# High and low parts for the GRU's update products, slot values on ScalarE, and a reordered program

## The diff under test

The folded GRU weights and the update columns are each kept as two fp32r parts, and each update product becomes three. The slot values are scaled by ScalarE, tile by tile. One of the two tiles of a normalisation goes to VectorE. GpSimd makes the routing masks and gates. The added experts of step 2 are summed in two chains. The last output is gated, transposed, added and stored in two pieces, after the sum of the other experts was added. The loads of the two GRU weights get a semaphore each, and the order of steps on all engines is changed.

```diff
-        gxw = sb("gxw", [P, G3 * D])
+        gxwh = sb("gxwh", [P, G3 * D], f32r)
+        gxwl = sb("gxwl", [P, G3 * D], f32r)
-        updT = sb("updT", [P, T])
+        kq1 = sb("kq1", [P, T])
...
             def value_gates():
                 act.wait_ge(vecA_ready, 1)
                 act.wait_ge(gxw_ps, 1)
-                act.activation(gxw[:, :], PS[:, 6, 0:G3 * D], ACT.Copy,
-                               scale=vec_a[:, R_IW:R_IW + 1]).then_inc(gxw_ready, 1)
+                act.activation(gxwh[:, :], PS[:, 6, 0:G3 * D], ACT.Copy,
+                               scale=vec_a[:, R_IW:R_IW + 1]).then_inc(gxw_high, 1)
...
+            def slot_values(s, i):
+                if i == 1:
+                    act.wait_ge(pn_ready, s // 2 + 1)
+                act.wait_ge(dve_done[s], DVE_AT["inv", i])
+                for t in range(MT * s, MT * s + MT):
+                    last = act.activation(pv[:, t, 0:D], pn_tok[:, t, :], ACT.Copy, scale=pv[:, t, D:D + 1])
+                last.then_inc(act_done[s], 1)
+
             def update_columns(s, i):
                 act.wait_ge(pe_done[s], PE_AT["update_columns", i])
-                act.activation(updT[:, cols(s)], SC(s)[:, 0:S], ACT.Copy).then_inc(act_done[s], 1)
+                act.activation(xh[:, cols(s)], SC(s)[:, 0:S], ACT.Copy).then_inc(act_done[s], 1)
...
+            def value_gates_low():
...
+                dve.scalar_tensor_tensor(gxwl[:, :], PS[:, 6, 0:G3 * D], vec_a[:, R_IW:R_IW + 1], gxwh[:, :].bitcast(f32),
+                                         ALU.mult, ALU.subtract).then_inc(gxw_ready, 1)
...
-            def slot_values(s, i):
-                if i == 1:
-                    dve.wait_ge(pn_ready, s // 2 + 1)
+            def row_inverse(s, i):
                 dve.wait_ge(act_done[s], ACT_AT["exps", i])
                 dve.reciprocal(pv[:, tiles(s), D], row_sum[:, tiles(s)]).then_inc(dve_done[s], 1)
-                dve.wait_ge(dve_done[s], DVE_AT["inv", i])
-                dve.tensor_tensor(pv[:, tiles(s), 0:D], pn_tok[:, tiles(s), :],
-                                  pv[:, tiles(s), D:D + 1].to_broadcast([P, MT, D]), ALU.mult).then_inc(dve_done[s], 1)
...
+            def update_low(s, i):
+                dve.wait_ge(act_done[s], ACT_AT["update_columns", i])
+                dve.tensor_tensor(xl[:, cols(s)], SC(s)[:, 0:S], xh[:, cols(s)].bitcast(f32), ALU.subtract).then_inc(dve_done[s], 1)
...
-            def normalise(s, k):
+            def normalise_odd(s, k):
+                t = MT * s + 1
                 dve.wait_ge(pool_done[s], POOL_AT["rstd", k])
-                norm(s, k)
+                dve.scalar_tensor_tensor(xn_tok[:, t, :], x_tok[:, t, :], mv[:, k, t, 0:1],
+                                         rs[:, k, t:t + 1].to_broadcast([P, D]), ALU.subtract, ALU.mult).then_inc(dve_done[s], 1)
...
+            def route_masks(s):
+                pool.wait_ge(dve_done[s], DVE_AT["ix"])
+                pool.wait_ge(half_tg_ready, 2)
+                pool.tensor_copy(ixf[:, tiles(s), :], ix[:, tiles(s), :]).then_inc(pool_done[s], 1)
+                pool.wait_ge(pool_done[s], POOL_AT["ixf"])
+                for q, n in ((q1, 0), (q2, 1)):
+                    for t in range(MT * s, MT * s + MT):
+                        last = pool.tensor_scalar(q[:, t, :], iota8[:, :], ixf[:, t, n:n + 1], half_tg[:, 2:3], ALU.is_equal, ALU.mult)
+                    last.then_inc(pool_done[s], 1)
...
+            def last_output(c):
...
+                dve.scalar_tensor_tensor(yg[1][:, w], down_bank(k)[:, w], vec[:, R_B2 + NE - 1:R_B2 + NE], wbc[:, k % NG, w],
+                                         ALU.add, ALU.mult).then_inc(last_gated, 1)
...
-            gate_output(15); add_sum(1); store_sum(1)
+            add_sum(1); last_output(0); last_output(1); store_sum(0, 1); store_sum(1, 1)
...
+            def update_products(bank, g, s, start, stop):
+                w = slice(g * D, (g + 1) * D)
+                pe.matmul(bank, gxwh[:, w], xh[:, cols(s)], start=start, stop=False)
+                pe.matmul(bank, gxwl[:, w], xh[:, cols(s)], start=False, stop=False)
+                return pe.matmul(bank, gxwh[:, w], xl[:, cols(s)], start=False, stop=stop)
+
             def update_gates(s, i):
                 if i == 1:
                     pe.wait_ge(gxw_ready, 1)
-                pe.wait_ge(act_done[s], ACT_AT["update_columns", i])
-                pe.matmul(GB(s)[:, 0:S], gxw[:, 0:D], updT[:, cols(s)], start=False, stop=False)
-                pe.matmul(GB(s)[:, S:2 * S], gxw[:, D:2 * D], updT[:, cols(s)], start=False, stop=True).then_inc(pe_done[s], 1)
+                pe.wait_ge(dve_done[s], DVE_AT["upd_low", i])
+                update_products(GB(s)[:, 0:S], 0, s, False, False)
+                update_products(GB(s)[:, S:2 * S], 1, s, False, True).then_inc(pe_done[s], 1)
...
-            down(62); down(63); sum_tokens(1); last_tokens(1)
+            sum_tokens(1); down(62); down(63); last_tokens(0, 1); last_tokens(1, 1)
```

In GpSimd's order the last two weight splits move, among others; the steps of routing and gates are new there:

```diff
-            split_up(6); sum_experts(3, 0); add_output(1); norm_rstd(2, 2); sum_experts(3, 1); norm_rstd(3, 2)
-            split_down(6); split_up(7); split_down(7); add_output(2); add_output(3); add_output(4); norm_rstd(3, 3)
...
+            sum_experts(1, 1); norm_rstd(0, 2); norm_rstd(1, 2); slot_rstd(3, 3); split_up(6); split_down(6)
+            split_up(7); norm_rstd(0, 3); norm_rstd(1, 3); norm_rstd(2, 1); norm_rstd(3, 1); route_masks(2)
+            route_gates(2); add_output(1); sum_experts(2, 0); route_masks(3); route_gates(3); sum_experts(2, 1)
+            sum_experts(3, 0); norm_rstd(2, 2); sum_experts(3, 1); norm_rstd(3, 2); add_output(2); add_output(3)
+            split_down(7); add_output(4); norm_rstd(2, 3); norm_rstd(3, 3); add_output(5); add_output(6)
```

More of the change, by code:

```diff
@@ L214, in flamingo_gated_two_layer_kernel @@
             "vecA_ps", "vecA_ready", "mq_ps", "mq_ready", "bias_ready", "dve_step"))
-        wT_ps, wT_ready, gxw_ps, gxw_ready = (sem(n) for n in ("wT_ps", "wT_ready", "gxw_ps", "gxw_ready"))
+        wihT_ps, wihT_ready, whhT_ps, whhT_ready, gxw_ps, gxw_ready = (sem(n) for n in (
+            "wihT_ps", "wihT_ready", "whhT_ps", "whhT_ready", "gxw_ps", "gxw_ready"))
+        gxw_high = sem("gxw_high")
         ctxT_ps, ctxT_ready, kq_ps, kq_ready = (sem(n) for n in ("ctxT_ps", "ctxT_ready", "kq_ps", "kq_ready"))
@@ L256, in flamingo_gated_two_layer_kernel @@
             "slots",
-            *each_iteration("squares", "hidden", "rows", "exps", "update_columns", "reset", "update", "candidate"),
+            *each_iteration("squares", "hidden", "rows", "exps", "pv", "update_columns", "reset", "update", "candidate"),
             "attn_keys", ("norm", 1), ("high", 1), "tanh", ("scaled", 0), ("scaled", 1), ("norm", 2), "query_columns",
@@ L261, in flamingo_gated_two_layer_kernel @@
             "first_norm",
-            *each_iteration("mse", "scaled", "neg_max", "inv", "pv", "su", "siv", "upd", "reset_state", "cand_in", "keep", "part",
+            *each_iteration("mse", "scaled", "neg_max", "inv", "su", "siv", "upd", "upd_low", "reset_state", "cand_in", "keep", "part",
                             "slots"),
[L264 to L268, removed]
+            "x1", ("st", 1), ("mv", 1), ("ve", 1), "vo", ("offset", 1), ("norm", 1), ("low", 1),
+            "lg", "m8", "dl", "ix",
+            *[("expert", j, e) for j in range(MT) for e in range(GE)], "x2_odd", "x2",
+            ("st", 2), ("mv", 2), ("ve", 2), ("offset", 2), ("norm", 2), "attn_max", "attn_inv", "x3",
+            ("st", 3), ("mv", 3), ("ve", 3), ("offset", 3), ("norm", 3), ("low", 3))
         POOL_AT = numbered(
-            *each_iteration("rst"), ("rstd", 1), ("pair", 0), ("sum", 0), ("pair", 1), ("sum", 1),
+            *each_iteration("rst"), ("rstd", 1), "ixf", "q1", "q2", "qd", "qs", "qt", "gw", ("pair", 0), ("sum", 0), ("pair", 1), ("sum", 1),
             ("rstd", 2), ("rstd", 3))
@@ L305, in down_bank, with last_bank @@
             return PS[:, 4 * (k // NE) + 2 + k % 2, :]
+        def last_bank(c):
+            return PS[:, 5 if c == 0 else 0, 0:S]
         def row(v):
@@ L373, in _ @@
                 load_gates(k)
-            store_half(1)
-            sp.wait_ge(stored, 32)
+            for c in range(2):
+                t2 = slice(HT + MT * c, HT + MT * c + MT)
+                sp.wait_ge(o_ready, 2 + c)
+                sp.dma_start(out_v[:, t2, :], o_tok[:, t2, :]).then_inc(stored, 16)
+            sp.wait_ge(stored, 48)
         @block.gpsimd
@@ L496, in gates, with state_weights, input_weights @@
                 act.activation(tg[:, :], g_raw[:, :], ACT.Tanh).then_inc(tg_ready, 1)
[L498 to L502, removed]
+            def state_weights():
+                act.wait_ge(whhT_ps, 1)
+                act.activation(whhT[:, :], PS[:, 5, 0:G3 * D], ACT.Copy, scale=0.5).then_inc(whhT_ready, 1)
+            def input_weights():
+                act.wait_ge(wihT_ps, 1)
```

(156 more changed lines are left out.)

252 lines of the change are left out of this document (115 added, 137 removed).

## What the kernel has to compute

```python
# step 1: slots = layernorm(x), P = ctx
Pn = rmsnorm(P, input_norm_w); k_proj = Pn @ Wk.T; v_proj = Pn @ Wv.T
for _ in range(3):
    q_proj = rmsnorm(slots, slot_norm_w) @ Wq.T
    attn = softmax(einsum('bkd,bmd->bkm', q_proj, k_proj) * SCALE, axis=-2)
    attn = attn / (sum(attn, axis=-1) + EPS)
    updates = einsum('bkm,bmd->bkd', attn, v_proj)
    gx = updates @ wih.T + bih; gh = slots @ whh.T + bhh   # thirds: r, z, n
    r = sigmoid(xr + hr); z = sigmoid(xz + hz); n = tanh(xn + r * hn)
    slots = (1 - z) * n + z * slots
x = x + tanh(g_xattn[0]) * slots
# step 2: two of eight experts per token, weighted by a softmax of the two logits
x = x + tanh(g_ffn[0]) * top2_linear_experts(layernorm(x))
x = x + tanh(g_xattn[1]) * attention(layernorm(x), ctx_1024)
# step 4: per expert e: gelu(x @ W1[e] + b1[e]) @ W2[e] + b2[e], 128 -> 512 -> 128
x = x + tanh(g_ffn[1]) * top2_mlp_experts(layernorm(x))
```

## The kernel as it stood

| | before |
|---|---|
| median of 3 runs | 228.39 us (228.3 to 228.4) |
| the profiled execution: its time / its span | 227.86 us / 226.1 us |
| TensorE busy | 202.4 us, 90% |
| VectorE busy | 175.8 us, 78% |
| ScalarE busy | 167.0 us, 74% |
| GpSimd busy | 94.0 us, 42% |
| granted TensorE clock | 0.995 of full speed |

### Profiler output for the unedited kernel

How to read it: one execution, slowest core, us unless ns; L and a number is a source line. 1 busy time by engine, 2 the same in 40 slices (tenths; PEclk the granted TensorE clock), 3 DMA queues, 4 the chain that set the end, 5 groups by cost and what they waited for, 6 DMA issues and landing times.

```text
span 226.1 us, 3471 instructions
## 1 busy us (share of the span) xinstructions
PE 202.4 (90%) x1025; PEld 161.0 (71%) x1025; DVE 175.8 (78%) x550; ACT 167.0 (74%) x391; POOL 94.0 (42%) x112
## 2 busy tenths in 40 slices
PE   0998999999978676998899998997999899999993
PEld 0686889888857455875688876765877788888861
DVE  2648687787899999799899999954879667676663
ACT  3495884697456366677987797799997698999970
POOL 3535669935546646112102346695142003222220
PEclk9999999999999999999999999999999999999998
DMA  4696420321100400000001601200000131071001
GB/s 130 183 198 187 116 74 0 88 56 46 48 0 3 139 0 3 0 3 0 0 0 45 193 1 46 94 3 0 0 0 4 35 107 46 0 183 53 0 0 46
DMA packets 15336, 12.05 MB, mean 53 GB/s; under 512 B 1678, under 2 KB 12230, under 8 KB 15318
## 3 DMA queue, kind: packets, MB, share of 16 engines
q1 hardware_dynamic: 15318, 11.84, 19.2%
HBM read 11.28 MB, written 0.56 MB: 52 GB/s over the span
## 4 chain that ended last, share of the span: by engine, by line
PE 56%; DVE 24%; ACT 11%; issue 6%; DMA 1%; POOL 0%; ACTq 0%; DVEq 0%; POOLq 0%
PE PS L1332 13%; PE PS L1068 5%; PE PS L1069 5%; PE PS L1070 5%; PE PS L1186 4%; DVE hl L967 4%; DVE x_tok L910 4%; PE PS L1063 3%; PE PS L1161 3%; ACT hh L649 2%; PE PS L1146 2%; ACT c_tok L652 2%; PE PS L1198 2%; PE PS L1199 2%; PE PS L1283 2%
## 5 line engine op out<-in xcount | busy, mean ns | idle before, releaser
L967 DVE TENSOR_TENSOR hl<-c_tok,hh 128x512 fp32r<-128x512 f32 x64 | 47.6, 746 | 17.4 <-ACT c_tok L652 16.9
L649 ACT ACTIVATE hh<-PS,vec 128x512 fp32r<-128x512 f32 x64 | 44.1, 690 | 10.6 <-PE PS L1070 6.4
L652 ACT ACTIVATE c_tok<-PS,vec 128x512 f32<-128x512 f32 x64 | 43.9, 686 | 0.7 <-DVE hl L967 0.7
L478 POOL TENSOR_TENSOR late<-late 128x512 f32<-128x512 f32 x12 | 19.7, 1641 | 42.1 <-DVE late L980 41.9
L1332 PE MATMUL PS<-hh,w2h 128*128 128x512 f32 x64 | 27.4, 429 | 2.6 <-DVE hl L967 2.4
L1068 PE MATMUL PS<-xh,w1h 128*128 128x512 f32 x64 | 26.0, 406 | 1.7 <-ACT c_tok L652 1.0
L1069 PE MATMUL PS<-xl,w1h 128*128 128x512 f32 x64 | 25.3, 396 | 0.0
L1332 PE MATMUL PS<-hh,w2l 128*128 128x512 f32 x64 | 25.3, 395 | 0.0
L1070 PE MATMUL PS<-xh,w1l 128*128 128x512 f32 x64 | 25.2, 394 | 0.0
L1332 PE MATMUL PS<-hl,w2h 128*128 128x512 f32 x64 | 25.1, 392 | 0.0
L460 POOL TENSOR_TENSOR rs<-ve,neg_half 128x2 f32<-128x2 f32 x12 | 9.5, 792 | 36.5 <-DVE ve L838 36.5
(11 more groups left out here) (225 smaller groups left out, 498.9 us busy)
## 6 DMA issues: line engine op xcount, KB each, us to landing
wbc<-gates_dram SPq DMA_DIRECT2D x16, 256.0 KB, 3.5
w1r<-in_L_ffn_W SPq DMA_DIRECT2D x8, 256.0 KB, 2.6
w2r<-in_L_ffn_W SPq DMA_DIRECT2D x8, 256.0 KB, 2.8
x_tok<-in_x SPq DMA_DIRECT2D x2, 256.0 KB, 3.4
c_tok<-in_ctx SPq DMA_DIRECT2D x2, 256.0 KB, 3.7
late<-in_L_xattn_Wo SPq DMA_DIRECT2D x1, 512.0 KB, 6.4
wbc<-in_L_ffn_We SPq DMA_DIRECT2D x1, 512.0 KB, 6.5
out_x<-pn_tok SPq DMA_DIRECT2D x2, 256.0 KB, 2.4
```

Source lines behind the costliest of these rows:

```text
L478: pool.tensor_tensor(acc[:, half_cols(h)], acc[:, half_cols(h)], yg[k % 2], ALU.add).then_inc(y1_added, 1)
L649: act.activation(hh[n % NH][:, :], up_bank(n), ACT.Gelu, bias=b)
L652: act.activation(hx[n % 2], up_bank(n), ACT.Gelu, bias=b).then_inc(gelu_ready, 1)
L967: dve.tensor_tensor(hl[n % NH][:, :], hx[n % 2], hh[n % NH][:, :].bitcast(f32), ALU.subtract).then_inc(hl_ready, 1)
```

## A guess before measuring

TensorE was taken as full from 20 to about 62 us, VectorE as busiest to 115 us, then TensorE nearly full to the end. 228.4 less 2, 2.5, 1 and 0.8 gave 222 us, between 217 and 227.

## On the chip

The edit saved 2.9% of the run time.

| | before | after |
|---|---|---|
| median | 228.34 us (4 runs, 227.98 to 228.4) | 221.51 us (4 runs, 221.35 to 221.87) |
| ratio, 95% interval | | 0.9706, 0.9689 to 0.9723 |
| profiled execution: time / span | 227.86 / 226.1 us | 221.58 / 219.6 us |
| TensorE busy | 202.4 us | 202.1 us |
| VectorE, ScalarE, GpSimd busy | 175.8, 167.0, 94.0 us | 167.0, 169.3, 102.5 us |

What follows compares the result with a forecast made beforehand.

Steps and rivals of the forecast that it cites:

- The GRU products: From 20 to about 62 us, where TensorE is full: 36 update products each save about 0.08 us, near 2 us.
- The masks, gates and slot values leave VectorE: From about 62 to 115 us, VectorE busiest: moving this work off it returns 2 to 3 of TensorE's 10 idle us.
- The 0.93 us row: Second stage: one small VectorE operation of the mask and gate work alone was said to hold the chain 0.93 us.
- Moving the last two weight splits: Near 150 us: putting these splits ahead of the gate sums should give about 1 us.
- The end in halves: At the end: adding the sum earlier and halves of 256 columns halve the 0.75 us product and last addition, about 0.8 us.
- The start is even: At the start of the kernel: taken as neither gain nor loss.
- The way to slower that was named: Low part and ScalarE's two scalings show 0.6 us in each of 12 passes, reordering gives nothing: 231.5 us; slower 0.08.

## Afterwards

### Why the prediction was right in its sum and not in its terms

222 us was forecast and 221.51 us measured. The main cause is that TensorE waits less for the engines that feed it: its idle time fell by 6.2 us (23.7 to 17.5 us) while the span fell by 6.5, and 3.9 of these lie between 60 us and the first expert unit of the second layer (9.1 to 5.2 us). Up to 1.7 us of that fall is no gain: TensorE ran at half clock for 3.4 us near 83 us, and half of this (an estimate) is work that took longer. The slower work also hides, in its busy time, what the cheaper update products save there.

This is a gain of parts and order together. The new order with none of the parts took 232.95 us, 4.8 us more than the kernel before. Taking one part out of the kernel after cost 1.7 us (the products), 3.3 us (masks and gates) or 6.0 us (slot values), 11.0 us together; taking all parts out cost 11.4 us. So the order loses by itself, and the parts win it back and more. In the old order they lost: with the update products and slot values changed there, in one placing of their steps, the kernel took 235.5 us, and with the masks alone moved 231.67 us, where the kernel before took 227.77 us.

Point by point:

- The GRU products save about 2 us where TensorE is full: right. One f32 product held the chain 0.43 us, three products of the parts 0.12 us each. With the products back in f32 the kernel after took 223.19 us, 1.7 us more, and TensorE was busy 2.6 us longer.
- The masks, gates and slot values leave VectorE, which gives 2 to 3 of TensorE's 10 idle microseconds back: this term is mis-sized. By idle time 2.2 to 3.9 us came back (9.1 to 5.2 us, with and without what the halved clock may account for), but by time it was more: the first GELU of the second layer's experts comes 6.5 us earlier, and 1.8 us of this go when the products are put back in f32, which leaves about 4.7 us to this stage. The reason holds only in part. The 0.93 us row that was taken for the masks' price was mostly a wait: the operation, a scaling on 128x2, took 1.00 us beside a GpSimd weight split that ended with it, and 0.28 us for the next sequence. The masks stayed in the chain, on GpSimd, 5.6 us for two sequences. Moved alone, in the old order, they cost 3.9 us, as they wait there behind GpSimd's weight splits and ScalarE then waits for GpSimd's gates. In the new order, putting them back on VectorE costs 3.3 us, 1.6 of it in a stretch of halved clock in the profiled execution.
- What the term left out is GpSimd's hold on VectorE. In the kernel before, VectorE's scaling of the output bias took 2.31 us beside a GpSimd subtraction; moving that subtraction one step ahead made it 0.29 us and the whole kernel 1.9 us faster. The row of 2.31 us could have been read from the profile of before. This is also why the slot values had to leave VectorE: in the new order six of their 12 multiplications were held by GpSimd, 4.4 us together, and the kernel took 227.53 us with them.
- Moving the last two weight splits gives about 1 us near 150 us: this step failed, though its wait was there. In the kernel before VectorE waited 1.28 us for a gate sum (`late`) that GpSimd began behind the splits, and TensorE then 1.44 us for VectorE (start, us, engine, what, [idle before <- what ended it]):

```profile
151.09 4.83 POOL L478 TENSOR_TENSOR late<-late 128x512 f32<-128x512 f32 x3
...
152.95 0.75 DVE L980 SCALAR_TENSOR_TENSOR late<-PS,vec,wbc 128x512 f32<-128x512 f32 x1 [1.28 <-POOL late L478]
...
153.62 1.16 DVE L967 TENSOR_TENSOR hl<-c_tok,hh 128x512 fp32r<-128x512 f32 x1
...
154.83 0.50 PE L1332 MATMUL PS<-hh,w2h 128*128 128x512 f32 x1 [1.44 <-DVE hl L967]
```

  In the kernel after that wait is gone, and one of 1.86 us for ScalarE stands in its place: behind the attention's exponentials of sequences 2 and 3, loading the function table for the GELU takes 1.28 us, then the GELU must be done twice. The kernel before has the same load, and TensorE waited 0.24 us behind it. In the chain of the kernel after (start, us, what):

```profile
145.25 1.56 ACT E L673 x7
...
146.82 1.28 ACT L692
...
148.70 0.69 ACT c_tok L695
...
149.44 0.50 PE PS L1137
```

  The Trainium skill (ScalarE: Activation LUTs, "What ACT_TABLE_LOAD costs") gives about 1283 ns for a load, and the trace agrees with its 1.28 us; the drain of about 1380 ns that the section adds is not seen, as the GELU starts 0.02 us behind the load. No weight split stands in this chain. From the 21st GELU to the last it took 69.5 us before and 70.0 us after, so nothing came of the 1 us.
- The end in halves gives 0.8 us: right, 0.7 us (7.34 for 8.03 us from the last GELU's start).
- The start is even: right in effect. The last operation of sequence 0's first pass starts at 26.93 us for 26.53.
- The way to slower that was named, the low part and the two scalings showing in every pass, is what happens with these two parts in the old order: TensorE then waits 5.0 us in 6 places for the low part and 2.4 us in 5 for the values. In the new order one wait of 1.0 us for the low part is left. That was the decisive question, and the prediction had no row to decide it.

So it was partly luck that the forecast came out: one term too small met one that did not come. Of the 6.8 us, 1.9 (the unblocked bias scaling), 1.7 (the products) and 0.7 (the end) stand on a run or on the two traces; their sum is 4.3 us if they add. The other 2.5 us are left to the fit of parts and order, which these runs show to exist but do not divide further.

### What to carry to other kernels

A step that makes one engine's work cheaper adds steps on others; ask of each pass what the consumer runs while these steps are done. Here the products in parts and the slot values on ScalarE cost 7.7 us together in the old order; in the new one, taking either back cost 1.7 and 6.0 us. Before moving work, look in the profile for operations of one shape whose durations differ by several times, and at what ran beside the long ones: one swap on another engine may be worth as much as the move.

### What the runs showed of the hardware

Some VectorE operations that read only SBUF were held by GpSimd's weight splits and similar wide operations until these ended: one on 128 columns took 2.31 us beside a split and 0.29 us without it, a multiplication on 256 columns 2.15 and 0.42 us. GpSimd's short power operations did not hold them: two such multiplications of the kernel before, each inside one of 0.7 us, took 0.43 and 0.44 us. Reciprocals on 128x2 in SBUF took 0.17 us and subtractions with one input in PSUM 0.41 us beside a busy GpSimd, and ScalarE's scalings kept to 385 to 403 ns. The Trainium skill (SBUF — State Buffer, "SBUF: two separate sides") says that a GpSimd operation excludes a VectorE operation in a two-port mode, or one with two SBUF inputs if GpSimd's reads SBUF too, from a shared pair of ports for the whole instruction, and the other way round. The trace agrees for the splits, as the long operations end within 0.3 us of GpSimd's; for the power operations it shows no such hold.

TensorE's granted clock fell to half, its level of 1.2 GHz, from about 82.8 to 86.2 us in the profile after, behind two microseconds (79 to 81 us) in which TensorE was busy 0.82 us. It cost nothing that can be seen: executions with a mean clock of 0.991 to 0.992 took 221.35 to 221.58 us, one at 0.996 took 221.87 us. Where it fell instead among the expert units, with the masks or the slot values back on VectorE, four units took 12.9 us for 11.3. Those 1.6 us are not the work that these edits put back; whether the edits moved the stretch there is not shown.
